# A DLRM tower on one core: two homes for the transposed rows, products in four blocks between the chunks, two picked tables, and SyncE rows in six tiles

## The chip, the cores and the metric

The kernel runs on one core of a Trainium2 chip. The metric is device microseconds of one execution: the median of the runs shown. Its engines are TensorE (PE in the profile, its weight loads PEld), VectorE (DVE), ScalarE (ACT), GpSimd (POOL) and SyncE (SP). Each works through its own instructions in order and waits on semaphores; a DMA is issued from the queue of SP, ACT or POOL.

## The reference

A batch of 2048 samples has 27 categorical features and 16 dense values. Each feature looks up a row of 128 floats in its own table (1000 to 125000 rows). All pairs of a sample's 27 rows give 351 inner products. The rows, the products and the dense values, 3823 numbers, go through three layers:

```python
e = jnp.stack([tbl_f[ids[:, f]] for f in range(27)], axis=1)      # 2048 x 27 x 128
inter = jnp.einsum('bfd,bgd->bfg', e, e)[:, triu_i, triu_j]       # 2048 x 351
h = jnp.concatenate([e.reshape(2048, -1), inter, dense_ctx], axis=1)
h = jnp.maximum(h @ W_top1 + b_top1, 0)                           # 3823 -> 512
h = jnp.maximum(h @ W_top2 + b_top2, 0)                           # 512 -> 256
return h @ W_top3                                                 # 256 -> 1
```

## The kernel before

The batch is cut into 16 tiles of 128 samples (`TILES`), and two tiles form a pair. All weights stay in SBUF. Every product with weights is taken in three passes, because float32 is split into a high half and a low half: high by high, high by low, low by high (`hi_passes`, `lo_pass`).

**Rows.** In a tile, 26 of the 27 features (`GATHERED`) come by gathers: POOL issues one indirect DMA per feature (`step` of the gpsimd program), which brings 128 rows into `rows[:, f, :]`, one sample per partition. There is one such place per feature, so the gather for the next tile waits until this tile's chunk has been transposed. The 26 features go in 7 chunks (`SIZES`, six of four and one of two; q counts them). In tiles 5, 9 and 13 (`SIDE_TILES`) one feature is not gathered by POOL: SP reads its 128 numbers into registers, 16 at a time, and issues one DMA per row (`fetch_side_rows`) into `side_rows`.

**The picked table.** Table 2 has 1000 rows and lies whole in SBUF, in halves (`table_hi`, `table_lo`). Its rows are taken by a product with one-hot columns: DVE compares the ids with row numbers (`make_hot`) and PE multiplies (`pick_rows`), four blocks of four multiplies for a pair of tiles, made during the odd tile ahead of the pair.

**A chunk.** PE transposes the chunk's rows into PSUM (`transpose_rows`). ACT rounds them to the high half (`embedding_hi`), DVE subtracts to get the low half (`embedding_lo`) and copies the unrounded values into `embT`, sorted by sample (`embedding_raw`). PE then multiplies both halves with the weights (`multiply_rows`, 12 multiplies of 512 columns for a chunk of four). There are two banks, and chunk q+2 is transposed after chunk q is multiplied.

**Products.** For each sample, PE multiplies its 27 columns of `embT` with themselves (`products`, 128 small multiplies per burst, two bursts). DVE turns the result into rows by sample (`products_by_sample`) and copies the pairs wanted, with the dense values, into `extra` (`extras`). PE transposes these three blocks (`transpose_extras`) and multiplies them (`multiply_extras`); ACT applies the first layer's maximum (`relu1`), PE transposes h1 (`transpose_h1`) and multiplies the second layer (`second_layer`), DVE does the last (`last_layers`).

**Order on PE.** It is written out by hand. Between two tiles (`between_tiles`) stand: burst 0, the last chunk's multiplies, the transposes of the next tile's chunk 0, the picked rows' multiplies, burst 1, the transposes of chunk 1. As `embT` exists once, the copies of the next tile's chunk 0 wait until both bursts are done. The layers of the tile before follow the chunks 0 to 3 of the next:

```python
after = {0: transpose_extras, 1: multiply_extras, 2: transpose_h1, 3: second_layer}
```

After the last tile (`after_the_last`) both bursts run in one go, 256 small multiplies, and then the rest in order. At the start, SP loads the weights pair by pair, ACT and DVE split them while tile 0 is under way; two pairs (`LATE`) are split in tile 1.

Of the kernel before, what the change touches and what calls it, by code (L numbers as in the profile page):

```python
# [7 lines left out]
F32 = mybir.dt.float32  # L8
# [5 lines left out]
P = 128  # L14
# [21 lines left out]
HOTS = len(PICKED) * TABLE_HOTS  # L36
# [18 lines left out]
BURSTS = 2  # L55

SIDE_TILES = [5, 9, 13]
SIDE = GATHERS - 1
SIDE_IDS_AT_ONCE = 16
TABLE_AFTER = [7]  # L60
# [47 lines left out]
def late_weights_after(n, q):  # L108

    return {(1, 1): [LATE], (1, 2): [LATE + 1]}.get((n, q), [])  # L110


def hots_in(tile, q):

    if tile.t == 0:
        return [(0, q - 2)] if 2 <= q < 2 + HOTS else []
    return [(tile.pair + 1, q - 1)] if tile.parity == 1 and 1 <= q <= HOTS and tile.t + 1 < TILES else []

# [5 lines left out]

def gathers_of(t, q):

    return [f for f in CHUNKS[q] if not (f == SIDE and t in SIDE_TILES)]

# [6 lines left out]
def build(nc, ids, pick_ids, side_ids, dense, tables, picked_tables, weights, b2, w3, out):  # L135
    with ExitStack() as ctx:
# [27 lines left out]
        embT = sb("embT", [P, P, FEATURES])  # L164
# [11 lines left out]
        pick_ids_sb = [sb(f"pick_ids_sb{k}", [P, TILES // 2, PAIR], I32) for k in range(len(PICKED))]  # L176
        side_ids_sb = sb("side_ids_sb", [1, len(SIDE_TILES) * P], I32)
        side_rows = sb("side_rows", [P, DIM])
# [7 lines left out]
        h1 = prod[:, :H1]  # L186
        extra = sb("extra", [P, EXTRAS])
        second_hi = sb("second_hi", [P, H1], F32R)
        second_lo = sb("second_lo", [P, H1], F32R)
        h2 = sb("h2", [P, H2])  # L190
# [11 lines left out]
        def second_bank(n):  # L202

            return misc if n < TILES else trans[0]
# [13 lines left out]
        table_hi_ready = sem("table_hi_ready")  # L218
        table_lo_ready = sem("table_lo_ready")
# [39 lines left out]
        def _(sp):  # L259
            def load_pick_ids(first, end, k):  # L260
                sp.dma_start(pick_ids_sb[k][:, first:end, :], pick_ids[k, first:end].partition_broadcast(P)
                             ).then_inc(pick_ids_loaded[k], 16)

# [7 lines left out]
            def load_table(k):  # L271
                load_pick_ids(0, 1, k)
                sp.dma_start(table_raw[k][:, :, :], picked_tables[k].rearrange("p (b d) -> p b d", b=ROW_BLOCKS)
                             ).then_inc(table_loaded[k], 16)
# [3 lines left out]
            for j in range(W_PAIRS):  # L278
                load_weights(j)
                if j in TABLE_AFTER:  # L280
                    load_table(TABLE_AFTER.index(j))
# [5 lines left out]
            def fetch_side_rows(i):  # L287
                if i >= 1:

                    sp.wait_ge(transposed, tile_of(SIDE_TILES[i - 1]).chunks(NQ - 1))  # L290
                for at in range(0, P, SIDE_IDS_AT_ONCE):
                    numbers = side_ids_sb[0:1, i * P + at:i * P + at + SIDE_IDS_AT_ONCE]
                    loads, found = nc.values_load_multi_w_load_instructions(
                        numbers, engines=[mybir.EngineType.SP], min_val=0, max_val=tables[SIDE].shape[0] - 1)
                    for p, row in enumerate(found):
                        sp.dma_start(side_rows[at + p:at + p + 1, :], tables[SIDE][bass.ds(row, 1), :]
                                     ).then_inc(side_loaded[i], 16)

            for k in range(len(PICKED)):
                load_pick_ids(1, TILES // 2, k)  # L300
# [10 lines left out]
        def _(pool):  # L311
# [8 lines left out]
            def step(tile, prev, n):  # L320
# [6 lines left out]
                for q, features in enumerate(CHUNKS):  # L327
# [13 lines left out]
        def _(act):  # L341
# [9 lines left out]

            def split_table(k):
                act.wait_ge(table_loaded[k], 16)
                nc.scalar.copy(table_hi[k][:, :, :], table_raw[k][:, :, :]).then_inc(table_hi_ready, 1)

            def pick_halves_hi(pair):
# [5 lines left out]
                nc.scalar.copy(pick_hi[:, :], picks).then_inc(pick_hi_ready, 1)  # L362

            def embedding_hi(tile, q, n):
                width = len(CHUNKS[q]) * P
# [6 lines left out]
                if n >= 1 or q >= 2:  # L372
# [24 lines left out]
            def step(tile, prev, n):  # L397

                before = {2: extras_hi, 3: relu1, 4: h1_hi}
                if n == 0:  # L400
                    split_weights(0)
# [424 lines left out]
```

## Time and profile before

| what | value |
|---|---|
| median of 3 runs (range) | 545.14 us (545.11 to 546.5) |
| the profiled execution, its own time | 545.62 us |
| its span | 543.8 us |
| mean granted TensorE clock | 0.997 |
| PE, DVE, ACT, POOL busy | 501.3, 252.3, 120.0, 394.1 us |
| POOL's gathers | 413, first start 2.9 us, last 520.9 us |

The span runs from the first to the last instruction of the program on the core. Times in the rows are microseconds from its start unless ns is written. An engine's busy time does not say whether it sets the end; the chain of waits, followed back from the last instruction, and the idle time in front of an instruction do.

### The profile page before, as it was taken

The page shows a single profiled execution, that of the slowest core. Times are in us where ns is not written, and L with a number is a line of the kernel's source. Part 1 is how long each engine was busy: PE and PEld are TensorE (multiplying, and loading weights), DVE is VectorE, ACT ScalarE, POOL GpSimd, SP SyncE. Part 2 cuts the span into 40 slices and gives each one's busy share as a digit, 9 for nine tenths or more (in the row PEclk, how much of TensorE's full clock was granted, in tenths as well). Part 3 has the DMA queues.
Part 4 walks back from the last instruction along what each step waited for, and adds up shares of the span by engine and source line. Part 5 has one row for each costly group of instructions (what it writes and reads, how often), then busy time and mean ns, then how long its engine had stood idle before and what let it go on. Part 6 is the DMA issues. An engine that isn't in the chain of part 4 may idle for free.

```text
span 543.8 us, 16318 instructions
## 1 busy us (share of the span) xinstructions
PE 501.3 (92%) x6384; PEld 407.5 (75%) x6384; DVE 252.3 (46%) x491; ACT 120.0 (22%) x214; POOL 394.1 (72%) x420
## 2 busy tenths in 40 slices
PE   0699999999999999999999999998999999999886
PEld 0477888878777787877877788787877778777674
DVE  2785735453352544335453452635335254433433
ACT  4983302112120111211112121211212011121211
POOL 6777777777777777777777777777777777777720
PEclk9989999999999999999999999999999999999999
DMA  8785122122221222222222222212122221222200
GB/s 281 253 260 178 51 55 57 54 57 55 55 53 53 54 55 57 55 57 53 53 57 56 56 54 54 54 53 59 54 58 55 55 52 53 55 54 55 54 25 2
DMA packets 17662, 38.89 MB, mean 72 GB/s; under 512 B 7650, under 2 KB 8675, under 8 KB 17587
## 3 DMA queue, kind: packets, MB, share of 16 engines
q0 software_dynamic: 13216, 27.09, 18.7%
q1 hardware_dynamic: 4370, 10.78, 6.0%
q8 instruction: 50, 0.82, 0.6%
q14 instruction: 26, 0.21, 0.1%
HBM read 37.83 MB, written 0.01 MB: 70 GB/s over the span
## 4 chain that ended last, share of the span: by engine, by line
POOL 53%; PE 24%; issue 18%; DMA 3%; DVE 1%; ACT 0%; POOLq 0%; DVEq 0%
POOL rows L332 53%; PE acc L606 6%; PE acc L610 5%; PE acc L607 5%; DMA rows<-table,ids_sb 3%; PE gram L676 2%; PE trans L602 2%; PE picks L626 1%; PE picks L625 1%; PE misc L714 0%; DVE prod L504 0%; PE misc L607 0%; PE misc L606 0%; PE misc L610 0%; DMA ids_sb<-ids 0%
## 5 line engine op out<-in xcount | busy, mean ns | idle before, releaser
L332 POOL DMA_INDIRECT rows<-table,ids_sb x413 | 393.3, 952 | 126.9 <-issue 122.8
L606 PE MATMUL acc<-w_hi,emb_hi 128*128 128x512 f32 x416 | 175.2, 421 | 0.2
L610 PE MATMUL acc<-w_hi,emb_lo 128*128 128x512 f32 x416 | 165.7, 398 | 0.0
L607 PE MATMUL acc<-w_lo,emb_hi 128*128 128x512 f32 x416 | 165.0, 397 | 0.0
L494 DVE TENSOR_TENSOR emb_lo<-trans,emb_hi 128x512 fp32r<-128x512 f32 (+1 forms) x112 | 73.0, 652 | 186.1 <-ACT emb_hi L375 186.1
L375 ACT CAST emb_hi<-trans 128x512 fp32r<-128x512 f32 (+1 forms) x112 | 62.4, 557 | 254.2 <-PE trans L602 203.3
L602 PE MATMUL trans<-ident,rows 128*128 128x128 f32 x413 | 66.9, 281 | 30.4 <-DMA rows<-table,ids_sb 29.9
L610 PEld LDWEIGHTS acc<-w_hi,emb_lo 128*128 128x128 f32 x416 | 78.7, 189 | 19.2
L606 PEld LDWEIGHTS acc<-w_hi,emb_hi 128*128 128x128 f32 x416 | 79.1, 190 | 15.4 <-DVE emb_lo L494 0.4
L607 PEld LDWEIGHTS acc<-w_lo,emb_hi 128*128 128x128 f32 x416 | 79.2, 190 | 14.3
L485 DVE COPY embT<-trans 128x512 f32<-128x512 f32 (+1 forms) x112 | 73.3, 654 | 20.9 <-PE trans L602 19.8
L602 PEld LDWEIGHTS trans<-ident,rows 128*128 128x128 f32 x413 | 47.7, 142 | 43.4 <-DMA rows<-table,ids_sb 25.9
L676 PEld LDWEIGHTS gram<-embT 128*27 128x27 f32 x4096 | 45.1, 104 | 24.4 <-issue 22.5
L676 PE MATMUL gram<-embT 128*27 128x27 f32 x4096 | 54.7, 193 | 7.2 <-issue 3.3
L504 DVE STREAM_TRANSPOSE prod<-gram 128x864 f32<-128x864 f32 x16 | 31.1, 1947 | 27.2 <-PE gram L676 27.2
L529 DVE TENSOR_TENSOR second_lo<-misc,second_hi 128x512 fp32r<-128x512 f32 x16 | 11.1, 692 | 31.7 <-ACT second_hi L395 31.7
L389 ACT ACTIVATE prod<-acc 128x512 f32<-128x512 f32 x16 | 9.6, 598 | 62.0 <-PE acc L610 62.0
L454 DVE TENSOR_SCALAR hot<-pick_ids_sb,row_number 128x256 fp32r<-128x256 int32 x64 | 21.2, 374 | 0.0
L606 PE MATMUL acc<-w_hi,second_hi 128*128 128x512 f32 x48 | 19.2, 399 | 0.6 <-ACT second_hi L382 0.6
L607 PE MATMUL acc<-w_lo,second_hi 128*128 128x512 f32 x48 | 19.1, 397 | 0.0
L395 ACT CAST second_hi<-misc 128x512 fp32r<-128x512 f32 x16 | 9.4, 587 | 43.0 <-PE misc L714 43.0
L350 ACT CAST w_hi<-w_raw 128x1024 fp32r<-128x1024 f32 x16 | 16.7, 1047 | 0.0
(63 smaller groups left out, 333.3 us busy)
## 6 DMA issues: line engine op xcount, KB each, us to landing
w_raw<-weights SPq DMA_DIRECT2D x16, 512.0 KB, 5.0
rows<-table,ids_sb POOLq DMA_INDIRECT x413, 2.5
side_rows<-table SPq DMA_DIRECT2D x384, 0.5 KB
pick_ids_sb<-pick_ids SPq DMA_DIRECT2D x1, 896.0 KB
table_raw<-table SPq DMA_DIRECT2D x1, 512.0 KB, 7.3
ids_sb<-ids SPq DMA_DIRECT2D x1, 195.0 KB, 2.6
pick_ids_sb<-pick_ids SPq DMA_DIRECT2D x1, 128.0 KB
b_sb<-b SPq DMA_DIRECT2D x1, 128.0 KB, 4.3
```

The lines of the kernel that those rows point to most:

```text
L332: nc.gpsimd.indirect_dma_start(rows[:, f, :], None, tables[f], bass.IndirectOffsetOnAxis(ap=ids_sb[:, tile.t * GATHERS + f:tile.t * GATHER ...
L350: nc.scalar.copy(w_hi[:, 2 * j:2 * j + 2, :], w_raw[:, 2 * j:2 * j + 2, :]).then_inc(w_hi_ready, 1)
L375: nc.scalar.copy(emb_hi[b][:, :width], trans[b][:, :width]).then_inc(hi_ready, 1)
L454: nc.vector.tensor_scalar(hot[g % 2][:, b, :], pick_ids_sb[k][:, pair, :], row_number[:, row:row + 1], None, ALU.is_equal).then_inc(hot_re ...
L485: nc.vector.tensor_copy(embT[:, :, f0:f0 + count], trans[b][:, :count * P].rearrange("d (f s) -> d s f", f=count)).then_inc(raw_ready, 1)
L494: nc.vector.tensor_tensor(emb_lo[b][:, :width], trans[b][:, :width], emb_hi[b][:, :width].bitcast(F32), ALU.subtract).then_inc(lo_ready, 1)
L504: nc.vector.transpose(prod[:, :].rearrange("p (f g) -> p g f", g=FEATURES), gram[:, :, 0:FEATURES].rearrange("p s g -> p g s")).then_inc(p ...
L602: last = nc.tensor.transpose(trans[tile.bank(q)][:, a * P:(a + 1) * P], of, ident[:, :])
L606: nc.tensor.matmul(into, hi, weight_hi, start=first, stop=False)
L607: nc.tensor.matmul(into, hi, weight_lo, start=False, stop=False)
L610: return nc.tensor.matmul(into, lo, weight_hi, start=False, stop=final)
L676: last = nc.tensor.matmul(gram[BLOCK32 * c:BLOCK32 * c + FEATURES, s, 0:FEATURES], e, e, start=True, stop=True)
```

## The change

- `embT` exists twice, one for even and one for odd tiles. The copies of a tile's chunk 0 wait for the products of two tiles ago.
- The products are made in four blocks of 64: blocks 0 and 1 stand after chunks 5 and 6 of the tile itself, blocks 2 and 3 after chunks 0 and 1 of the next. `between_tiles` goes; the chunks of neighbouring tiles run on in one order.
- DVE turns the products at chunk 3. The extras are transposed at chunk 2 and multiplied at chunk 3, h1 is transposed at chunk 4, the second layer is multiplied at chunk 5, and the last layers are done at chunk 0 of the tile after that. `h2` moves into a part of `prod`.
- Table 7 is kept in SBUF too, and its rows are picked in the pairs 2, 4, 6 and 7 (tiles 4, 5, 8, 9, 12 to 15); in the other tiles they are gathered. The ids for picking are loaded pair by pair, from ACT's queue. Hot blocks stand at the chunks 1, 2, 4 and 5, two at each where two tables are picked.
- SP brings rows in six tiles (3, 5, 7, 9, 11, 13) with two buffers, and reads the numbers without bounds.
- The SBUF set aside for POOL's DMA descriptors is given as 4096 bytes per partition (`dynamic_dma_scratch_size`); before, no size was given.

```diff
-PICKED = [2]
-GATHERED = [f for f in range(FEATURES) if f not in PICKED]
-ORDER = GATHERED + PICKED
+PICKED = [7, 2]
+SECOND = [2, 4, 6, 7]
+GATHERED = [f for f in range(FEATURES) if f not in PICKED] + PICKED[:1]
+ORDER = GATHERED + PICKED[1:]
+PICKED_AT = FEATURES - len(PICKED)
-BURSTS = 2
+BURSTS = 4
-SIDE_TILES = [5, 9, 13]
-SIDE = GATHERS - 1
+SIDE_TILES = [3, 5, 7, 9, 11, 13]
+SIDE = PICKED_AT - 1
+SIDE_BUFFERS = 2
...
+def picked_in(pair):
+    return [0, 1] if pair in SECOND else [1]
...
+        pair, slots = tile.pair + 1, [1, 2, 4, 5]
...
+def rows_of(t, q):
+    return [f for f in CHUNKS[q] if not (f >= PICKED_AT and t // 2 in SECOND)]
...
-        embT = sb("embT", [P, P, FEATURES])
+        embT = [sb(f"embT{b}", [P, P, FEATURES]) for b in range(2)]
...
             def fetch_side_rows(i):
-                if i >= 1:
-                    sp.wait_ge(transposed, tile_of(SIDE_TILES[i - 1]).chunks(NQ - 1))
+                if i >= SIDE_BUFFERS:
+                    sp.wait_ge(transposed, tile_of(SIDE_TILES[i - SIDE_BUFFERS]).chunks(NQ - 1))
...
                     loads, found = nc.values_load_multi_w_load_instructions(
-                        numbers, engines=[mybir.EngineType.SP], min_val=0, max_val=tables[SIDE].shape[0] - 1)
+                        numbers, engines=[mybir.EngineType.SP])
...
+            def load_pick_ids(pair, k):
+                if pair >= 1:
+                    act.wait_ge(hot_ready, hots_before(pair) * HOT_BLOCKS)
+                act.dma_start(pick_ids_sb[k][:, :], pick_ids[k, pair].partition_broadcast(P)
+                              ).then_inc(pick_ids_loaded[k], 16)
...
-                if q == 0 and n >= 1:
-                    dve.wait_ge(gram_ready, tile.t)
+                if q == 0 and tile.t >= 2:
+                    dve.wait_ge(gram_ready, tile.t - 1)
...
-                for q in range(NQ):
-                    if prev is not None and q in before:
-                        before[q](prev, n)
...
+                for q in range(NQ - 1):
+                    if prev is not None and q == 3:
                         products_by_sample(prev, n)
                         extras(prev, n)
+                    embedding_lo(tile, q)
+                    if prev is not None and q == 4:
+                        extras_lo(prev, n)
+                    embedding_raw(tile, q)
...
+                    if n >= 2 and q == 0:
+                        last_layers(tile_of(n - 2))
...
-            def between_tiles(tile, prev, n):
-                products(prev, n, 0)
-                multiply_rows(prev, NQ - 1, n - 1)
-                transpose_rows(tile, 0, n)
-                multiply_picks(prev, n)
-                products(prev, n, 1)
-                transpose_rows(tile, 1, n)
...
+            def last_chunks(tile, prev, n):
+                multiply_rows(tile, NQ - 2, end=1)
+                products(tile, 0)
+                products(tile, 1)
+                second_layer(prev, n)
+                products(tile, 2)
+                products(tile, 3)
+                multiply_rows(tile, NQ - 2, first=1)
+                multiply_rows(tile, NQ - 1)
...
+                for q in range(NQ if n < TILES - 1 else NQ - 2):
+                    multiply_rows(tile, q)
+                    for pair, k, part, count in hots_in(tile, q):
+                        pick_rows(pair, k, part, count)
+                    if q == NQ - 1:
+                        multiply_picks(tile)
+                    if prev is not None:
+                        if q == 0:
+                            products(prev, 2)
+                        if q == 1:
+                            products(prev, 3)
+                        if q == 3:
+                            multiply_extras(prev, n)
+                        if q == 5:
+                            second_layer(prev, n)
+                    if q >= NQ - 2:
+                        products(tile, q - (NQ - 2))
+                        transpose_rows(following, q - (NQ - 2))
+                    else:
+                        if n == TILES - 1 and q == NQ - 3:
+                            multiply_picks(tile)
+                        transpose_rows(tile, q + 2)
+                    if prev is not None and q == 2:
+                        transpose_extras(prev, n)
+                    if prev is not None and q == 4:
+                        transpose_h1(prev, n)
+                if n == TILES - 1:
+                    last_chunks(tile, prev, n)
...
-    nc = bacc.Bacc("TRN2", target_bir_lowering=False, num_devices=1)
+    nc = bacc.Bacc("TRN2", target_bir_lowering=False, num_devices=1, dynamic_dma_scratch_size=4096)
```

## Rows read from the trace of the kernel before

**Rows 1.** The page: engines' busy time, the chain's shares, two groups of DVE.
```profile
PE 501.3 (92%) x6384; PEld 407.5 (75%) x6384; DVE 252.3 (46%) x491; ACT 120.0 (22%) x214; POOL 394.1 (72%) x420
...
POOL 53%; PE 24%; issue 18%; DMA 3%; DVE 1%; ACT 0%; POOLq 0%; DVEq 0%
...
L494 DVE TENSOR_TENSOR emb_lo<-trans,emb_hi 128x512 fp32r<-128x512 f32 (+1 forms) x112 | 73.0, 652 | 186.1 <-ACT emb_hi L375 186.1
...
L504 DVE STREAM_TRANSPOSE prod<-gram 128x864 f32<-128x864 f32 x16 | 31.1, 1947 | 27.2 <-PE gram L676 27.2
```

**Rows 2.** One line's instructions, the gathers: ns min/median/max, first and last start.
```profile
L332 POOL DMA_INDIRECT rows<-table,ids_sb x413: 940/944/1923, 2.9 to 520.9; - x138
...
DMA to landing us min/median/max: 2.4/2.5/7.1
```

**Rows 3.** POOL in order of time, the last gathers: start, us, what, idle before.
```profile
519.61 0.95 POOL L332 DMA_INDIRECT rows<-table,ids_sb  x1 [0.30 <-issue]
520.86 0.94 POOL L332 DMA_INDIRECT rows<-table,ids_sb  x1 [0.30 <-issue]
```

**Rows 4.** Who waited for whom: us in total, times, the longest.
```profile
PE trans L602 <- DMA rows<-table,ids_sb: 29.9, 21, 11.5
...
POOL rows L332 <- PE trans L602: 2.7, 9, 0.3
```

**Rows 5.** PE in order of time, the last tile.
```profile
520.88 0.66 PE L602 MATMUL trans<-ident,rows 128*128 128x128 f32 x4
521.29 0.48 PE L606 MATMUL acc<-w_hi,emb_hi 128*128 128x512 f32 x1
...
524.17 0.40 PE L606 MATMUL acc<-w_hi,pick_hi 128*128 128x512 f32 x1
...
524.87 0.38 PE L602 MATMUL trans<-ident,rows 128*128 128x128 f32 x2
...
526.58 1.77 PE L676 MATMUL gram<-embT 128*27 128x27 f32 x189
530.27 0.76 PE L676 MATMUL gram<-embT 128*27 128x27 f32 x67 [1.92 <-issue]
...
533.87 0.49 PE L692 MATMUL misc<-ident,extra 128*128 128x128 f32 x3
```

**Rows 6.** PE in order of time, a hot block's end and a chunk of two.
```profile
266.63 0.28 PE L626 MATMUL picks<-hot,table_lo 128*128 128x256 f32 x1
266.75 0.38 PE L602 MATMUL trans<-ident,rows 128*128 128x128 f32 x2
...
268.37 0.39 PE L606 MATMUL acc<-w_hi,emb_hi 128*128 128x512 f32 x1
```

**Rows 7.** PE's weight loads in order of time, two bursts of products.
```profile
269.86 1.01 PEld L676 LDWEIGHTS gram<-embT 128*27 128x27 f32 x81 [0.37 <-issue]
271.07 0.55 PEld L676 LDWEIGHTS gram<-embT 128*27 128x27 f32 x47 [0.20 <-issue]
...
274.38 1.01 PEld L676 LDWEIGHTS gram<-embT 128*27 128x27 f32 x100 [0.36 <-issue]
...
276.38 0.31 PEld L602 LDWEIGHTS trans<-ident,rows 128*128 128x128 f32 x3
```

**Rows 8.** POOL and DVE in order of time, the split of the picked table.
```profile
28.03 1.92 POOL L332 DMA_INDIRECT rows<-table,ids_sb  x1 [0.30 <-issue]
...
27.92 1.22 DVE L438 TENSOR_TENSOR table_lo<-table_raw,table_hi 128x1024 fp32r<-128x1024 f32 x1
```

**Rows 9.** SP's lines, one batch of 16 rows, and the loads of the run.
```profile
L293 SPq FUSED_REGOPS  x16: 147/147/152, 204.4 to 208.2; - x16
...
L293 SPq TENSOR_LOAD <-side_ids_sb x24: 1133/1223/1264, 47.3 to 416.9; - x24
...
L296 SPq FUSED_REGOPS  x16: 37/37/42, 208.5 to 215.0; - x16
...
L296 SPq DMA_DIRECT2D side_rows<-table x16: 224/224/270, 208.6 to 215.1; - x16
```

More of the change, by code:

```diff
@@ L186, in build @@
         h1 = prod[:, :H1]
+        h2 = prod[:, H1:H1 + H2]
         extra = sb("extra", [P, EXTRAS])
@@ L447, in make_hot @@
                 if part == 0:
-                    dve.wait_ge(pick_ids_loaded[k], 16 if pair == 0 else 32)
+                    loads = sum(k in picked_in(p) for p in range(pair + 1))
+                    dve.wait_ge(pick_ids_loaded[k], 16 * loads)
                 if count >= 2:
@@ L453, in make_hot @@
                     row = part * HOT_BLOCKS + b
-                    nc.vector.tensor_scalar(hot[g % 2][:, b, :], pick_ids_sb[k][:, pair, :], row_number[:, row:row + 1],
+                    nc.vector.tensor_scalar(hot[count % 2][:, b, :], pick_ids_sb[k][:, :], row_number[:, row:row + 1],
                                             None, ALU.is_equal).then_inc(hot_ready, 1)
@@ L545, in step @@
             def step(tile, prev, n):
-                before = {2: extras_lo, 4: h1_lo}
+                if tile is None:
+                    last_layers(tile_of(prev.t - 1))
+                    products_by_sample(prev, n)
+                    extras(prev, n)
+                    extras_lo(prev, n)
+                    h1_lo(prev, n)
+                    last_layers(prev)
+                    return
                 if n == 0:
@@ L577, in step @@
                         if q == 2:
-                            split_table(0)
+                            split_table(1)
                     for j in late_weights_after(n, q):
                         split_weights(j)
-                    if tile is not None:
-                        for pair, g in hots_in(tile, q):
-                            make_hot(pair, g)
+                    if n == 2 and q == 3:
+                        split_table(0)
+                    for pair, k, part, count in hots_in(tile, q):
+                        make_hot(pair, k, part, count)
+                q = NQ - 1
+                embedding_raw(tile, q)
+                if picks_taken_after(tile, q):
+                    pick_raw(tile)
+                if prev is not None:
+                    h1_lo(prev, n)
+                embedding_lo(tile, q)
+                if picks_taken_after(tile, q):
+                    pick_halves_lo(tile.pair)
+                if n == 0:
+                    for j in weights_after(q):
+                        split_weights(j)
             over_unrolled(dve, step)
@@ L624, in pick_rows @@
                     row = part * HOT_BLOCKS + b
-                    nc.tensor.matmul(into, table_hi[k][:, row, :], hot[g % 2][:, b, :], start=row == 0, stop=False)
-                    last = nc.tensor.matmul(into, table_lo[k][:, row, :], hot[g % 2][:, b, :], start=False,
+                    nc.tensor.matmul(into, table_hi[k][:, row, :], hot[count % 2][:, b, :], start=row == 0, stop=False)
+                    last = nc.tensor.matmul(into, table_lo[k][:, row, :], hot[count % 2][:, b, :], start=False,
@@ L652, in multiply_rows @@
                     pe.wait_ge(h1_ready, tile.t - 1)
                 pe.wait_ge(lo_ready, tile.chunks(q))
-                for a, f in list(enumerate(CHUNKS[q]))[first:end]:
+                features = rows_of(tile.t, q)
+                for a, f in list(enumerate(features))[first:end]:
                     part = slice(a * P, (a + 1) * P)
@@ L821 @@
     build(nc, ap["ids"], ap["pick_ids"], ap["side_ids"], ap["dense"], [ap[f"table{f}"] for f in GATHERED],
-          [ap[f"table{f}"] for f in PICKED], ap["weights"],
+          [ap[f"picked{f}"] for f in PICKED], ap["weights"],
           ap["b2"], ap["w3"], out)
```

262 lines of the change are left out of this document (123 added, 139 removed).

## The prediction
> **What bounds the kernel now.** I read the page first: PE is busy for 92% of the span, POOL for 72%, yet the chain that ended last lies on POOL for 53% and on "issue" for 18% [rows 1]. "Issue" is POOL's pause between two gathers, so the next view was POOL's own line: 413 gathers from 2.9 to 520.9 us [rows 2], one every 1.25 us with 0.94 of work in it (519.61 to 520.86 [rows 3]), and only 2.7 us of waiting for PE in the run [rows 4]. POOL never rests; it is the pacemaker. PE is close behind: from 11.5 us on it waits only some 18 us for gathers (29.9 less the first 11.5 [rows 4]). So I need both sums, per tile of 128 samples.
>
> POOL: 413/16 x 1.257 (518.0/412 [rows 2]) = 32.4 us.
> PE: a chunk of four rows is 3.29 (520.88 to 524.17 [rows 5]): 0.41 up to the first of 12 multiplies, 2.88 for these; six make 19.7. A multiply in a stream is 0.233 (three in 0.70 to 524.87). The chunk of two is 1.62 (266.75 to 268.37 [rows 6]). Extras: three transposes at 0.11 ((0.49-0.27)/2 [rows 5]) and nine multiplies, 2.4; h1 transposes 0.4; second layer 12 x 0.12 [rows 6] = 1.4; picked rows 0.7; hot blocks 16 x 0.12 per pair of tiles = 0.95 per tile. The two bursts of 128 products last 1.8 (269.86 to 271.07+0.55) and 2.0 (274.38 to 276.38 [rows 7]); entering and leaving a burst is 0.1 to 0.2 more, an estimate from what the multiplies after transposes lose (2.88-12x0.233 = 0.08 [rows 5]) on either side; 4.0 together. Sum 31.2, 1.2 less than POOL. That is the slack the change has.
>
> **The change, part by part.**
>
> *Gathers.* 16 x 26 = 416 rows; 8 now come by picking and 6 by SyncE instead of 3, so 402 instead of 413: 11 x 1.25 = 13.75 us off POOL's end. Each tile costs 25.1 x 1.257 = 31.6.
> The second table needs one more subtraction of its low half on DVE. The one that exists, 1.22 us at 27.92, lies on a gather that took 1.92 instead of 0.94 [rows 8], so the second costs POOL between 0 and 1.2; I take 0.6. The last gather then starts at 520.9-13.75+0.6 = 507.7.
>
> *The scratch of POOL's descriptors, 4096 bytes instead of the default.* No row shows what POOL does when it is full. Two gathers are under way at a time (2.5 us to land at a pitch of 1.25 [rows 2, 3]), at most six (7.1). Between 0 and one landing per gather (1.25 more, 500 us); I take 0, because no step of the pitch appears anywhere in 413 gathers beyond those that lie on DVE work.
>
> *Picking eight tiles.* Four pairs more: 64 multiplies at 0.12 = 7.5 us on PE, less eight transposes, 0.9. DVE makes 32 more pairs of hot rows; it is 46% busy [rows 1], and the two buffers only hold it back until PE has used the block before, which is a chunk earlier. Its selections are needed a chunk later. 0, and about 1 us per chunk if that cover went.
>
> *Products in four blocks.* Now 4 x 64. What a block costs is the open size. From below: the last burst ran 189 in 1.77, (1.77-0.19)/188 = 8.4 ns each [rows 5], so 0.54. From above: half of today's bursts, 0.90 to 1.00 [rows 7]. In those, the first 81 and 100 weight loads take 1.01 us and 0.20 us of idle stands only behind the 81 [rows 7]: a block of 64 ends before that. At 1.01/100 to 1.01/81 per load it takes 0.65 to 0.80; I take 0.65, which is nearest to the longer row of loads. With 0.2 for entering and leaving, four make 3.4 per tile against 4.0.
>
> PE's new sum: 31.2 - 0.95 + 1.4 (twelve tables' worth of hot blocks over 16 tiles) - 4.0 + 3.4 = 31.0. POOL's is 31.6. POOL still leads, by 0.6 per tile and some 8 us over the run.
>
> *Two homes, and layers two chunks later.* The copies of the next tile no longer wait for the burst. What is late next: DVE now waits for the fourth block ahead of chunk three's low half, and behind that wait stand the transposition of the products, 1.95, three copies, and the low half, 0.65 [rows 1], for which PE waits. PE meanwhile has a chunk (3.29), four transposes and three of the extras, about 4.1. So 1.5 us are left for the copies: hidden; gone, it costs at most some tenths per tile. H1, second layer and last layers each follow their producer by a chunk.
>
> *Id loads on ACT's queue.* Twelve issues, behind a wait for hot rows that DVE finished a chunk before. Queued behind it is the high half of the next tile's chunk 0, which PE wants about 3 us later (chunk of two, picked rows, a block). ACT is busy 22% [rows 1]. 0.
>
> *SyncE rows in six tiles.* A batch of 16 rows today: a load of 1.2, 16 checks of the number (204.4 to 208.2, 0.25 each), 16 issues (208.6 to 215.1) [rows 9], 12.0 in all. Without bounds the checks have nothing to do: 8.0 a batch, 64 per tile. From 48 us on, as now (47.3 [rows 9]), the six land by 114, 178, 242, 306, 370 and 434. The last is wanted when POOL has done 352 gathers, 2.9 + 352 x 1.257 + 2.5 = 448. Hidden, with 14 us to spare.
>
> *Path to the end.* Tile 15's last chunk has one gathered row, so the chunk before is complete with the last gather but one: 507.7 - 1.25 + 2.5 = 508.95, and chunk 4 at 503.95. From there PE has four transposes, three of the extras, a chunk and the extras' nine multiplies: 0.41 + 0.33 + 2.88 + 2.1 = 5.7, so chunk 5 is transposed at 509.7 instead of 520.88 [rows 5]: 11.2 earlier.
> Then, to the last extras' transposes: before 533.87 - 520.88 = 13.0 [rows 5]. After: chunk 4's multiplies 3.29, six for picked rows 1.4, five transposes 0.55, three multiplies 0.9, 128 products 1.8 + 0.2, the second layer of tile 14 that stood elsewhere 1.4 + 0.1, 128 products 1.9, twelve multiplies 2.9: 14.4. The break of 1.92 in today's burst of 256 [rows 5] goes, a second layer and a picked row come. From there to the end nothing changes, 543.8 - 533.87 = 9.9.
> Span: 509.7 + 14.4 + 9.9 = 534.0. The profiled execution took 545.62, 1.8 beyond its span, and stands 0.5 above the median of 545.14; so 535.8 against the profiled run and **535.3** against the median, 1.8% less.
>
> A rule that speaks against one step: the bursts' gaps. today's bursts show idle of 0.20 us behind 81 loads and a break of 1.92 behind 189 products [rows 5, 7], while no chunk of multiplies shows any. The Trainium skill (Runtime: NRT & Kernel Launch, Instruction fetch mechanics) says that an engine's instructions are refilled in blocks of 256 and that crossing a block is mostly hidden. By that rule crossings go with the count of instructions, not with how the products are cut, and the gaps would stay; whether these gaps are such crossings no row shows. The second rival is what it would do here.
>
> **Rivals.**
>
> *SyncE is too late (slower).* Place: the transposes of the last chunk in tiles 3 to 13. Price: whatever the row takes beyond 64 us per tile, six times, less the 14 to spare. It decides from 66.3 us per tile, 18 ns per row of 500. An unbounded number may need one more address step; the one before each issue takes 37 ns of a pitch of 0.43 for three instructions (6.5/15 [rows 9]), so with its pause some 0.08: 74 us per tile, the sixth landing 46 later than wanted. PE itself stands some 4 behind POOL there, so the end moves by about 40: 575. If the 147 ns step before each check stayed (0.19 with its pause), 88 us per tile and about 660. For it: the margin is 4%. Against: the 16 steps of 147 ns all end before the first issue of their batch [rows 9], apart from the address steps, so they belong to the check.
>
> *PE becomes the bound.* If the gaps stay as many per product, a block takes 0.9 to 1.0, PE has 32.0 to 32.4 per tile against 31.6, and over 14 tiles it falls 6 to 11 behind, of which POOL's lead of a tile's start takes some 2: 539 to 544, near 541. For it: every burst shows a gap, and the margin is 0.15 per block. Against: no idle comes in the first 64 loads of the two bursts shown.
>
> *POOL slower with the small scratch.* From 34 ns per gather (13.75/402) nothing is left; at 0.1 per gather 562. Nothing in the rows speaks for it.
>
> *The rows do come out, but the end is shorter.* With no loss from the table and no gap in the last blocks, 533.
>
> **How the numbers follow.** Forecast (POOL leads, 532 to 538) 0.63; PE bound 0.20, with one part in six of it within 0.3% of before; SyncE late 0.09; scratch 0.03; something on DVE or ACT in PE's way, at up to 0.6 per tile 536 to 545, 0.05. A measurement of this kernel tells 0.3%, 1.6 us, from no change. Faster 0.63 + 0.165 + 0.025 = 0.82, same 0.05, slower 0.13. The range runs from 531 to 544: it takes in the whole of the PE-bound case and leaves out the late SyncE and the scratch. For the forecast alone it is 532 to 538.
>
> **What would show it.** Gathers 402, still 1.25 apart, the last at about 507.7. Blocks of 64 that last 0.6 to 0.7 and PE still waiting for gathers, by some 20 us; if that wait falls to the first tile's and blocks last 0.9, the second rival holds. SyncE: a batch every 8.0 us, the last row issued near 432, and no wait of a transpose for the side rows. Chunk 5 of tile 15 transposed at 509.7 and 24.3 from there to the end. The prediction is wrong if POOL's pitch differs, if the transposes of a side tile wait, or if PE's wait ends on DVE's low halves instead of on gathers.

## The result and the profile after

The changed kernel takes 539.64 us in the median of four executions (537.51 to 540.74), against 545.82 for the kernel before beside it (545.11 to 546.82): ratio 0.9881, 95% interval 0.9845 to 0.9917. On the 545.14 us of before that is 538.7 (536.7 to 540.6). The forecast was 535.3: the kernel is faster, inside the range of 531 to 544, but about 3 us of the forecast gain of 9.8 are missing. The profiled execution is the quickest of the four: 537.51, span 535.9, where 535.8 and 534.0 were forecast. No trace shows the other three, so the trace accounts for 1.9 us of the miss, and the experiments' ratios have to speak for the rest.

The page of the changed kernel: engines' busy time, then the chain that ended last.
```profile
PE 504.4 (94%) x6440; PEld 414.2 (77%) x6440; DVE 264.1 (49%) x524; ACT 120.5 (22%) x215; POOL 381.7 (71%) x409
...
PE 81%; POOL 11%; issue 4%; DMA 3%; ACT 0%; DVE 0%; POOLq 0%; DVEq 0%
```
Before, POOL had 53% of the chain and PE 24% [rows 1]. Now PE has 81%. The waits say the same (us in total, times, longest):
```profile
PE trans L653 <- DMA rows<-table,ids_sb: 22.9, 10, 13.5
PE acc L658 <- issue: 2.0, 1, 2.0
...
POOL rows L351 <- DMA ids_sb<-ids: 3.6, 1, 3.6
POOL rows L351 <- PE trans L653: 1.8, 6, 0.3
```
PE's waits for gathers fell from 21 to 10 [rows 4], and 13.5 of the 22.9 us is the start. The last of the ten, of 0.55 us, lies in tile 3:
```profile
129.54 0.65 PE L653 MATMUL trans<-ident,rows 128*128 128x128 f32 x4 [0.55 <-DMA rows<-table,ids_sb]
```
POOL never stands still for PE: its six waits are no longer than its usual 0.30 between gathers. So POOL runs at its own pace all the time, and PE at its own from 130 us on. Two lines among the waits are new: POOL's first wait, 3.6 instead of 1.3, and a wait on "issue" of 2.0 in PE's multiplies.

The gathers of the changed kernel (ns min/median/max, first and last start) and, of its last tile, PE in order of time:
```profile
L351 POOL DMA_INDIRECT rows<-table,ids_sb x402: 940/945/1184, 5.2 to 507.4; - x134
```
```profile
510.06 0.60 PE L653 MATMUL trans<-ident,rows 128*128 128x128 f32 x4
...
516.02 1.27 PE L726 MATMUL gram<-embT 128*27 128x27 f32 x128
...
518.83 0.21 PE L726 MATMUL gram<-embT 128*27 128x27 f32 x1
519.40 1.26 PE L726 MATMUL gram<-embT 128*27 128x27 f32 x127 [0.36 <-issue]
520.58 0.49 PE L657 MATMUL acc<-w_hi,emb_hi 128*128 128x512 f32 x1
523.12 0.49 PE L658 MATMUL acc<-w_lo,emb_hi 128*128 128x512 f32 x1 [2.05 <-issue]
...
525.79 0.49 PE L742 MATMUL misc<-ident,extra 128*128 128x128 f32 x3
```
These lines answer to [rows 2, 5]. The forecast's sum against them, in the profiled execution:

| stretch | forecast | measured |
|---|---|---|
| POOL's first gather starts | 2.9 | 5.15 |
| first to last gather | 504.8 | 502.26 |
| last gather to chunk 5's transposes | 2.0 | 2.64 |
| from there to the end (the tail) | 24.3 | 25.8 |
| span | 534.0 | 535.9 |

Two of the errors nearly cancel, so the agreement within 2 us is partly luck. Three stretches came out longer than forecast, and each has its own cause; the experiments take them one by one.

### The profile page after: what moved, and what is told of

It reads as the page before. It is cut to its first block, busy times and chain, and to the rows that moved or that the text cites. A ratio compares the mean times of both kernels' runs of the same rounds, so it can differ in the third digit from the quotient of the medians.

```text
span 535.9 us, 16901 instructions
## 1 busy us (share of the span) xinstructions
PE 504.4 (94%) x6440; PEld 414.2 (77%) x6440; DVE 264.1 (49%) x524; ACT 120.5 (22%) x215; POOL 381.7 (71%) x409
## 4 chain that ended last, share of the span: by engine, by line
PE 81%; POOL 11%; issue 4%; DMA 3%; ACT 0%; DVE 0%; POOLq 0%; DVEq 0%
PE acc L657 18%; PE acc L661 18%; PE acc L658 18%; POOL rows L351 11%; PE trans L653 9%; PE gram L726 8%; DMA rows<-table,ids_sb 2%; PE picks L675 2%; PE picks L676 2%; PE misc L657 1%; PE misc L764 1%; PE misc L661 1%; PE misc L658 1%; PE misc L742 1%; DMA ids_sb<-ids 1%
## 5 line engine op out<-in xcount | busy, mean ns | idle before, releaser
L351 POOL DMA_INDIRECT rows<-table,ids_sb x402 | 380.9, 948 | 125.8 <-issue 120.4
L533 DVE TENSOR_TENSOR emb_lo<-trans,emb_hi 128x512 fp32r<-128x512 f32 (+2 forms) x112 | 71.8, 641 | 188.4 <-ACT emb_hi L402 188.4
L661 PE MATMUL acc<-w_hi,emb_lo 128*128 128x512 f32 x408 | 162.3, 398 | 0.0
L402 ACT CAST emb_hi<-trans 128x512 fp32r<-128x512 f32 (+2 forms) x112 | 61.5, 550 | 338.7 <-PE trans L653 331.4
L653 PE MATMUL trans<-ident,rows 128*128 128x128 f32 x402 | 66.6, 286 | 23.5 <-DMA rows<-table,ids_sb 22.9
L657 PEld LDWEIGHTS acc<-w_hi,emb_hi 128*128 128x128 f32 x408 | 77.7, 190 | 13.5
L524 DVE COPY embT<-trans 128x512 f32<-128x512 f32 (+2 forms) x112 | 72.6, 648 | 12.5 <-PE trans L653 12.5
L495 DVE TENSOR_SCALAR hot<-pick_ids_sb,row_number 128x256 fp32r<-128x256 int32 x96 | 30.9, 377 | 10.9 <-PE picks L676 10.9
L675 PE MATMUL picks<-hot,table_hi 128*128 128x256 f32 x96 | 24.2, 282 | 0.0
L676 PE MATMUL picks<-hot,table_lo 128*128 128x256 f32 x96 | 24.2, 280 | 0.0
L676 PEld LDWEIGHTS picks<-hot,table_lo 128*128 128x128 f32 x96 | 18.1, 188 | 1.4
L675 PEld LDWEIGHTS picks<-hot,table_hi 128*128 128x128 f32 x96 | 18.0, 188 | 1.4
```

Of the source, the lines that this page charges most:

```text
L351: nc.gpsimd.indirect_dma_start(rows[:, f, :], None, tables[f], bass.IndirectOffsetOnAxis(ap=ids_sb[:, tile.t * GATHERS + f:tile.t * GATHER ...
L402: nc.scalar.copy(emb_hi[b][:, :width], trans[b][:, :width]).then_inc(hi_ready, 1)
L524: nc.vector.tensor_copy(embT[tile.parity][:, :, features[0]:features[0] + count], trans[b][:, :count * P].rearrange("d (f s) -> d s f", f= ...
L533: nc.vector.tensor_tensor(emb_lo[b][:, :width], trans[b][:, :width], emb_hi[b][:, :width].bitcast(F32), ALU.subtract).then_inc(lo_ready, 1)
L653: last = nc.tensor.transpose(trans[tile.bank(q)][:, a * P:(a + 1) * P], of, ident[:, :])
L657: nc.tensor.matmul(into, hi, weight_hi, start=first, stop=False)
```

## The experiments

Each ran beside the kernel before on the same chip, four to twelve executions each. Ratios are to before, the column "us" is the ratio times 545.14. Not all rows come from one chip, so they are compared by their ratios.

| kernel | gathers | median, us | ratio (95%) | us |
|---|---|---|---|---|
| changed kernel | 402 | 539.64 | 0.9881 (0.9845 to 0.9917) | 538.7 |
| later ids | 402 | 537.80 | 0.9851 (0.9832 to 0.9869) | 537.0 |
| tail apart | 402 | 539.03 | 0.9871 (0.9854 to 0.9888) | 538.1 |
| fewer gathers | 387 | 534.54 | 0.9784 (0.9763 to 0.9805) | 533.4 |
| the same, blocks of 128 | 387 | 538.27 | 0.9858 (0.9836 to 0.9881) | 537.4 |
| half the products | 402 | 537.36 | 0.9863 (0.9840 to 0.9887) | 537.7 |
| order alone | 413 | 549.09 | 1.0068 (1.0045 to 1.0090) | 548.8 |
| order and side rows | 410 | 544.51 | 0.9987 (0.9972 to 1.0001) | 544.4 |
| the same, later ids | 410 | 542.35 | 0.9942 (0.9922 to 0.9961) | 542.0 |
| six picked tiles, seven side tiles | 403 | 535.14 | 0.9815 (0.9791 to 0.9838) | 535.1 |
| 32 transposes ahead | 402 | 537.07 | 0.9845 (0.9823 to 0.9867) | 536.7 |
| 64 transposes ahead | 402 | 535.87 | 0.9825 (0.9803 to 0.9847) | 535.6 |
| later ids, 32 transposes | 402 | 533.90 | 0.9777 (0.9753 to 0.9802) | 533.0 |

**Which engine paces: less work for POOL, less for PE.**
```diff
-    return [f for f in rows_of(t, q) if not (f == SIDE and t in SIDE_TILES)]
+    return [f for f in rows_of(t, q) if not (f == SIDE and t in SIDE_TILES) and not (f == 0 and t >= 1)]
```


> The changed kernel without the gathers of row 0 in tiles 1 to 15 (387 instead of 402; PE transposes the row of tile 0 again, so all of PE's work stays). It takes 15 x 1.25 = 18.8 us of work off POOL. Forecast's theory (POOL paces, PE has 31.0 us per tile): the end comes 0.6 x 15 = 9 us earlier, 530 to 531. Theory P (PE paces from the first tiles on, at about 31.4 us per tile): only PE's last pauses behind tile 1 go, some 3 us: 536 to 538, and PE waits for no gather after tile 1.

```diff
-                        if q == 0:
+                        if q == 0 and n == 1:
                             products(prev, 2)
-                        if q == 1:
+                        if q == 1 and n == 1:
                             products(prev, 3)
...
-                if burst == BURSTS - 1:
+                if burst == (1 if 1 <= tile.t < TILES - 1 else BURSTS - 1):
                     last.then_inc(gram_ready, 1)
```


> The changed kernel without the third and fourth block of products in tiles 1 to 14 (their half of the products is left as it was; gathers, picks and multiplies stay). It takes 14 x 2 x 0.96 = 27 us of work off PE. Theory B (PE and POOL are now balanced to 0.1 us per tile, so neither alone is worth much): POOL's last gather stays at 507 to 508 and only what PE lags behind it goes, 1 to 3 us: 536.5 to 538.5. Theory P (PE alone paces): 15 us or more off, under 525.

Taking 18.8 us off POOL gives 5.3 by the ratios, taking 27 off PE gives 1.0. The first lies between what the forecast's theory said (530 to 531) and what theory P said (536 to 538), at 534.5; the second is as theory B said. The traces side with theory P in the first: with 387 gathers PE's last wait for one ends at 24.9 us, tile 4 starts 2.66 us earlier than in the changed kernel (143.54 instead of 146.20) and tile 15 only 2.96. The two spans differ by 3.74; where the rest of the 5.3 lies no trace shows. With the gathers out of the way PE's own pace can be read: the first transposes of tile 3 and of tile 15, in the changed kernel and then in the one with 387 gathers.
```profile
111.69 0.66 PE L653 MATMUL trans<-ident,rows 128*128 128x128 f32 x4
...
489.53 0.66 PE L653 MATMUL trans<-ident,rows 128*128 128x128 f32 x4
```
```profile
109.62 0.63 PE L653 MATMUL trans<-ident,rows 128*128 128x128 f32 x4
...
486.57 0.66 PE L653 MATMUL trans<-ident,rows 128*128 128x128 f32 x4
```
(489.53-111.69)/12 = 31.49 us per tile, and 31.41 with POOL out of the way. POOL's pace over the same twelve tiles goes from the first gather of tile 3 to that of tile 15, in the changed kernel:
```profile
103.28 0.95 POOL L351 DMA_INDIRECT rows<-table,ids_sb  x1 [0.30 <-issue]
...
477.41 0.95 POOL L351 DMA_INDIRECT rows<-table,ids_sb  x1 [0.31 <-issue]
```
(477.41-103.28)/12 = 31.18. So here PE is the slower by 0.3 us per tile and falls 3.7 behind POOL. Little of that reaches the end, because POOL was ahead: chunk 5 of the last tile is transposed 2.64 after the last gather, where POOL alone imposes 2.0 (508.12 to 510.13 with half the products). With half the products the page's chain goes back to POOL, and PE waits for gathers again (PE's first line of waits, then the chain):
```profile
PE trans L653 <- DMA rows<-table,ids_sb: 40.8, 33, 13.8
```
```profile
POOL 65%; issue 21%; PE 10%; DMA 2%; ACT 0%; POOLq 0%; DVE 0%; DVEq 0%
```
What this shows: the forecast's lead of POOL, 0.6 per tile, was not there. From tile 4 on PE sets the pace, as the second rival said, but by 0.3 per tile and not by 0.4 to 0.8. Over the whole run the two engines come out level to 0.6 us, so work taken off one of them brings much less than its own length.

**What cutting the products costs.** The kernel with 387 gathers, and in it
```diff
-BURSTS = 4
+BURSTS = 2
...
-                        if q == 0:
-                            products(prev, 2)
-                        if q == 1:
-                            products(prev, 3)
```
with two blocks of 128 in the last tile as well.

> As the run with 387 gathers, and the products in two blocks of 128 behind chunks 5 and 6 instead of four of 64. PE is the bound in both, so the difference is what the cutting costs PE. Forecast's terms (0.65 + 0.2 a block of 64; 2.0 a block of 128): 0.6 us per tile more than with four blocks, about 9 us longer. Theory I (the pauses in the products go with the count of instructions; cutting adds only the entering and leaving of a block, 0.2 each): 0.4 us per tile less, some 6 us shorter.

Blocks of 128 are 4.0 us slower by the ratios: the forecast's sign, under half its size; theory I falls. Counted over both traces from 60 us on, a block of 128 takes 1.89 us from its first record to the next instruction (30 blocks) and a block of 64 0.80 (56 blocks); the shortest are 1.20 and 0.67. So a block without a pause costs what I took (0.65), and small blocks do lose less to pauses; but the pauses do not vanish. Away from both ends the pace with blocks of 128 is (492.07-111.70)/12 = 31.70 per tile against 31.41, so 0.28, about the 4.0 over the run. (In the tail of its profiled execution the granted TensorE clock stood at the lower of its two levels, 1.2 instead of 2.4 GHz, from 526.0 to 529.4 us, behind the last products and a pause of 2.04; the multiplies there came 0.43 us apart instead of 0.23. This lies outside the pace.) Two neighbouring blocks of the changed kernel, PE in order of time:
```profile
365.87 0.74 PE L726 MATMUL gram<-embT 128*27 128x27 f32 x64
366.54 0.66 PE L653 MATMUL trans<-ident,rows 128*128 128x128 f32 x4
...
369.93 0.85 PE L726 MATMUL gram<-embT 128*27 128x27 f32 x64
370.70 0.66 PE L653 MATMUL trans<-ident,rows 128*128 128x128 f32 x4
```
The first block is followed after 0.67, the second after 0.77; over 57 blocks of the changed kernel the mean is 0.816, and only 14 are free of a pause. What makes these short pauses no run shows. To that comes 0.094 ahead of a block (0.327 between the last multiply and the first product instead of 0.233).

**The first ids.** The changed kernel's first microseconds: the issues of SP and ACT, and POOL's first gather.
```profile
0.76 0.42 SPq L296 DMA_DIRECT2D ids_sb<-ids  x1
0.76 0.39 ACTq L375 DMA_DIRECT2D pick_ids_sb<-pick_ids  x1
...
5.15 1.10 POOL L351 DMA_INDIRECT rows<-table,ids_sb  x1 [3.57 <-DMA ids_sb<-ids]
```
ScalarE's load of pick ids, 128 KB, now leaves in the same instant as the 13 KB of the first gather ids. Before, the first gather started at 2.9 [rows 2]. The test moves one line:
```diff
                 if n == 0:
-                    load_pick_ids(0, 1)
                     split_weights(0)
                     split_weights(1)
+                    load_pick_ids(0, 1)
```


> The changed kernel with ScalarE's first load of pick ids issued behind its first two weight splits (about 10 us) instead of at 0.76 us, beside SyncE's load of the first gather ids. Theory S (the early load delays the first ids, and with them POOL and PE): the first gather starts at 2.9 us instead of 5.15 and PE's first transpose at 11.5 instead of 13.5; since PE has hardly a pause after tile 1, the whole run moves: 2.0 us less, 535.5 in the profiled execution against 537.51, the median from 539.6 to 537.6. Rival N (the first ids are late for another reason, such as the new small scratch or chance): first gather at 5.1, time within 0.5 us of the changed kernel.

> The run with 410 gathers (one picked table, side rows in six tiles), which POOL paces, with ScalarE's first load of pick ids behind its first weight splits. Theory S: the first gather starts 2.5 us earlier (2.9 instead of 5.49) and the end comes 2.2 to 2.6 us earlier, 542.0 against 544.5: the early load costs a POOL-paced kernel its whole delay. Rival (tile 0 is paced by the weights, so that a later start is made good there): within 0.7 us.

The first gather comes at 2.89 and 2.76 us. Where POOL paces (410 gathers), the whole delay comes back: 2.5 us by the ratios, and in the trace the last gather is at 516.19 instead of 518.77. In the changed kernel itself the ratios give 1.6 us, and their intervals overlap; in its profiled execution PE starts 2.12 us earlier than in the changed kernel's, the second tile 1.0 earlier, the third 0.6 later, and chunk 5 of the last tile stands at 510.0 in both: two early gathers were stretched by 0.87 and 0.55 us, where the changed kernel's longest stretch is 0.24, and behind them PE sets the pace. Rival N falls by the start times; how much of the 2.12 is kept is seen only together with the next fault, below.

**Order, side rows, second table.**
```diff
-SECOND = [2, 4, 6, 7]
+SECOND = []
...
-SIDE_TILES = [3, 5, 7, 9, 11, 13]
+SIDE_TILES = [5, 9, 13]
```


> The changed kernel with one picked table and side rows in tiles 5, 9, 13 only: 413 gathers as before, but the new homes, blocks and order (the second table is still loaded and split, for nothing). Forecast's theory (only the count of gathers moves POOL's end): the last gather at 520 to 522, the end no earlier than before, 545 to 548. Rival O (the order gives something by itself, because PE no longer makes POOL or VectorE wait): under 543.

The second of the two edits left out:

> The changed kernel with one picked table, side rows in six tiles: 410 gathers. POOL paces here by either theory (PE has some 31.0 us per tile without the second table's blocks, POOL 25.6 x 1.25 = 32.1): 3 x 1.25 = 3.75 us less than the run with 413 gathers, 542 to 544; so the eight tiles of the second table give the changed kernel 3 to 5 us, not the 10 that eight gathers are worth on POOL, because PE takes over.

The new order by itself is slower than before, by 3.7 us, somewhat more than I expected; rival O falls. Its gathers are as many and as dense as before (1.25 apart) but the first starts at 5.64, and the last at 523.48 instead of 520.86 [rows 3], so 2.6 of the 3.7 us are the late start. The three gathers that SyncE takes over give 4.4 us by the ratios (3.75 expected), and the second table's eight 5.8, more than the 3 to 5 expected and less than their 10. So the change is +3.7 - 4.4 - 5.8 = -6.5.

**The pause in the tail.** The rows of the last tile above show two pauses on "issue": 0.36 after 129 records of products, 2.05 after 257 records (256 products and a multiply). (The second layer's 12 records, which stand between the two bursts in every kernel here, are left out of these counts.) They lie 128 records apart, and each record has a weight load beside it, so 256 instructions. First I tried to thin the products out:
```diff
                 products(tile, 0)
+                multiply_rows(tile, NQ - 2, first=1, end=2)
                 products(tile, 1)
                 second_layer(prev, n)
                 products(tile, 2)
+                multiply_rows(tile, NQ - 2, first=2, end=3)
                 products(tile, 3)
-                multiply_rows(tile, NQ - 2, first=1)
+                multiply_rows(tile, NQ - 2, first=3)
```


> The changed kernel with the four blocks of the last tile parted by three multiplies each, instead of two blocks of two back to back around a second layer. Theory D (the idle of 2.05 us behind the last products comes from 256 short instructions taken too fast, one after another): it shrinks to under 0.5 and the time falls by 1.2 (then VectorE's transposition of the products, 1.9 and three copies, is what the extras wait for) to 2.0 us. Rival C (such idle goes with the count of instructions, wherever they stand): 2 us of idle stays somewhere between 516 and 526 us and the time moves by less than 0.5.

PE in order of time, the last block of that run, and the extras:
```profile
522.41 0.69 PE L726 MATMUL gram<-embT 128*27 128x27 f32 x59
523.98 0.25 PE L726 MATMUL gram<-embT 128*27 128x27 f32 x5 [0.89 <-issue]
...
526.70 0.55 PE L742 MATMUL misc<-ident,extra 128*128 128x128 f32 x3 [0.88 <-DVE extra L558]
```
The pause stands after 3 x 64 + 59 products and 6 multiplies, again 257 records; it is smaller, but the products end later, VectorE is late with the extras, and nothing is gained (0.5 us, within the intervals). Neither theory had this right: thinning halves the pause, and the time does not move. To move the place alone, without touching the tail:
```diff
             pe.wait_ge(ident_ready, 1)
+            for _ in range(32):
+                nc.tensor.transpose(trans[0][:, :P], ident[:, :], ident[:, :])
```


> The changed kernel with 32 transposes of the identity, whose result nobody reads, on PE ahead of its first wait (64 instructions, some 4 us of the 13.5 in which PE waits anyway). Every later instruction of PE stands 64 places further on; no other work is moved. Theory C (the 2.05 us of idle in the tail comes where PE's stream of instructions reaches a fixed boundary while it runs short instructions): the idle of 1.8 to 2.05 behind the last products moves to another place or falls below 1, and the tail from chunk 5's transposes shrinks from 25.8 to about 24; if so 1 to 2 us less in all. Theory D (the 256 fast records by themselves bring it): 1.8 to 2.05 us at the same place, tail 25 to 26, time within 0.7 us.

With `range(64)`:

> As the run with 32 transposes ahead, with 64 (128 instructions, some 8 us of the 13.5). Theory C: the idle in the tail at a third place or below 1 us, other than with 0 and with 32. Theory D: again 1.8 to 2.05 us behind the last products.

PE in order of time, the last products and the extras with 32, then with 64 transposes ahead:
```profile
518.00 1.27 PE L728 MATMUL gram<-embT 128*27 128x27 f32 x128
...
520.82 1.00 PE L728 MATMUL gram<-embT 128*27 128x27 f32 x97
522.45 0.42 PE L728 MATMUL gram<-embT 128*27 128x27 f32 x31 [0.63 <-issue]
...
525.70 0.49 PE L744 MATMUL misc<-ident,extra 128*128 128x128 f32 x3
```
```profile
517.89 1.27 PE L728 MATMUL gram<-embT 128*27 128x27 f32 x128
...
520.70 0.74 PE L728 MATMUL gram<-embT 128*27 128x27 f32 x65
521.86 0.72 PE L728 MATMUL gram<-embT 128*27 128x27 f32 x63 [0.42 <-issue]
...
525.41 0.49 PE L744 MATMUL misc<-ident,extra 128*128 128x128 f32 x3
```
128 + 97 = 225 = 257 - 32 and 128 + 65 = 193 = 257 - 64: the pause comes at the same place in the count of instructions, whatever stands there, and inside the products it costs 0.4 to 0.6 instead of 2.05. The tail shrinks from 25.8 to 23.8 and 23.6 us. Theory D falls. The run with half the products agrees: 28 blocks less are 28 x 128 = 14 x 256 instructions, and its pause of 1.8 us stands where it stood. The Trainium skill (Runtime: NRT & Kernel Launch, Instruction fetch mechanics) says that instructions are fetched in blocks of 256 and that crossing a block is mostly hidden. The spacing agrees with the first half, to the instruction; the second half does not hold for this tail.

The trace shows what PE waits for there. The page counts the packets of kind "instruction" (packets, MB, share), here in the changed kernel and then with half the products:
```profile
q8 instruction: 51, 0.84, 0.7%
```
```profile
q8 instruction: 37, 0.61, 0.5%
```
14 packets go with the 14 x 256 instructions of PE, so q8 carries PE's instructions, 256 to a packet. Every long pause of a tail, in all 14 runs, ends 1.2 to 1.6 us after such a packet has landed, and 2.2 to 2.9 us after it has started. In the changed kernel the packet runs from 520.45 to 521.76, PE has nothing more to do from 521.07 on and goes on at 523.12; with 32 transposes ahead the packet runs from 520.24 to 521.12, PE works until 521.82 and goes on at 522.45. So in the tail PE waits for its own instructions, and the price is what is left of these 2.2 to 2.9 us when the work in hand runs out. The short pauses inside the blocks of 64 are something else: ahead of those over 0.1 us in the changed kernel the last packet landed 0.7 to 16 us before.

In time the two runs are 2.0 and 3.0 us below the changed kernel by the ratios, both with overlapping intervals, the second by 0.0002. Their profiled executions, spans 535.8 and 535.5, reach chunk 5 of the last tile about 2 us later than that of the changed kernel did, so the gain shows in the medians, not in a comparison of single spans. One side effect: PE runs the 32 transposes from 1.5 to 6.6 us and then waits, and the granted TensorE clock is at the lower level from 11.1 to 21.3 us, in the changed kernel from 24.1 to 27.5. Tile 1 starts at 46.23 instead of 49.19, so no loss from it shows.

**Two ways to a faster kernel.**
```diff
-SECOND = [2, 4, 6, 7]
+SECOND = [2, 4, 6]
...
-SIDE_TILES = [3, 5, 7, 9, 11, 13]
+SIDE_TILES = [3, 5, 7, 9, 11, 13, 15]
```
and the later ids:

> The changed kernel with ScalarE's first ids later, the second table picked in six tiles instead of eight, and side rows in seven tiles (3 to 15) instead of six: 403 gathers, and 1.65 us of work less on PE (two pairs' blocks of 0.95 each, less two transposes). Theory B (PE leads POOL by about 0.1 us per tile): a little faster than with the later ids alone (537.8), 535.5 to 537. Rival: seven side tiles are too many for SyncE (63 us each from 48 on, the last landing near 491, wanted at 505): if it is late, over 540.

It came to 535.1, as expected, and SyncE is not late. But theory B does not get the credit: chunk 5 of the last tile is transposed at 509.58, hardly earlier than with the later ids alone (509.98), while the tail is 23.8 us instead of 25.1: its count of instructions is another, and the pause of 1.8 is not there (0.64 inside the products). The next run separates the two:

> The changed kernel with both repairs that leave its work as it is: ScalarE's first load of pick ids behind its first weight splits, and 32 unread transposes ahead on PE. Picks, gathers and side rows are as in the changed kernel. If the two faults (the late first ids, 1.6 to 2 us; the idle in the tail, 1.3 to 2 us) are all that stands between it and the run with six picked tiles and seven side tiles (535.1), it comes to 534.5 to 536. If the trade of picks for gathers counts by itself (PE 1.65 us less work, as theory B had it), it stays at 536.5 or more. In the tail the idle stands again inside the last products, after 97 records, at 0.6 us.

533.9 us, below the expected 534.5 to 536, 5.7 us (1.0%) below the changed kernel by the ratios, intervals apart; the pause stands after 97 records, 0.65 us. With 402 gathers and all eight picked tiles it is no slower than the run with the trade (the intervals overlap by 0.1%). So the trade of picks for gathers shows no gain, and the two faults are worth more than what the forecast missed. On top of the later ids the 32 transposes give 4.0 us by the ratios, on top of the transposes the later ids give 3.7, each with intervals apart. That is more than each gave alone (2.0 and 1.6), and the tail explains only 1.3 of the 4.0 (25.1 to 23.8); what the rest is no run shows. This version beats both kernels.

## Why the prediction was right and wrong

- *Gathers, pace and scratch: right.* 402 gathers, median pitch 1.249 us in both traces, so the smaller scratch costs nothing that shows; the last started at 507.4 (507.7 forecast). This hid two errors. POOL started 2.2 us late, and it lost 1.4 us to stretched gathers where I had carried over 3.35 and added 0.6 for the second table: the split of the first table stretched one gather by 0.24 here and by 0.98 before [rows 8], by where it happened to fall; the split of the second table stretched none.
- *"Id loads on ACT's queue: 0": failed.* I asked what is queued behind the twelve issues, not what the first runs beside. It costs POOL's first gather 2.2 us; 2.5 us of time where POOL paces, about 1.6 here.
- *Blocks of 64: the mis-sized term.* 0.65 + 0.2 = 0.85 was taken; it is 0.816 + 0.094 = 0.91, since pauses come in blocks of 64 too. "No idle in the first 64 loads of the two bursts shown" [rows 7] was a reading of two bursts out of 32. Four blocks are 0.24 per tile; PE's whole is 31.41 against 31.0. Most of the other 0.17 comes from a mean: the forecast spread twelve tables' hot blocks over 16 tiles, but ten of them fall into the tiles 3 to 14, at 1.9 us each 1.6 per tile instead of 1.4. In the same way POOL has 25.1 gathers per tile over the run but 299/12 = 24.9 in these tiles, 31.18 us. So POOL's lead of 0.6 was not there; in these tiles PE is 0.3 slower. The second rival named the right place, and by the sign that the prediction gave for it (PE's wait for gathers falls to the first tile's; here 1.3 us are left after the start of tile 1) its mechanism is the one seen; its price (32.0 to 32.4 per tile) was too high, and its range of 539 to 544 holds the median of 539.64 by its edge, not the profiled 537.51.
- *"The break of 1.92 in today's burst of 256 goes": failed.* It stood 128 records further on, behind the products, at 2.05. The break belongs to a place in the stream, where PE waits for its next instructions, not to a burst of 256. Without it, 25.8 - 2.05 = 23.75 would have been under the forecast 24.3.
- *SyncE: right.* SP's rows in the changed kernel (count, ns min/median/max, first and last start):
```profile
L316 SPq FUSED_REGOPS  x768: 37/37/46, 50.6 to 431.5; - x192
L316 SPq MOVE side_rows<-table x768: 29/29/29, 50.7 to 431.6; - x192
```
The step of 147 ns [rows 9] went with the checks; (431.6-50.7)/767 is 0.50 us a row, 63.6 per tile (64 forecast). The last row is issued at 431.6 (forecast landing 434), and no transpose waits for one.
- *Waits on VectorE hidden: right.* PE's list of waits holds none on VectorE's low halves.

## What to carry to other kernels

When a load moves to an idle queue, look at which transfers leave in the same microsecond, above all at the first one that every engine waits for. When the bound has 4% of slack, a change that moves work to the second engine needs its price per piece from many pieces, not from two, and the paces of two engines have to be taken over the same stretch. A pause on "issue" that reappears a fixed number of instructions from the start is a matter of place: a few unread instructions ahead, where the engine waits anyway, show it, and may be worth 2 us.

## What the runs showed of the hardware that was not expected

- PE's pauses on "issue" in the tail follow the count of instructions: 128 pairs of load and multiply apart, moved by exactly 32 and 64 records. Each ends 1.2 to 1.6 us after a packet of 256 instructions has landed. What one costs varies: 0.30 to 0.89 us inside the last products of ten runs, but 1.92 in the kernel before [rows 5], and 1.8 to 2.05 in the multiplies directly behind 256 products of five runs. What decides when a packet starts no run shows.
- Two loads issued at 0.76 us on two queues: the 13 KB that POOL waits for let its first gather start at 5.15 instead of 2.9 us. Which resource they share no run shows.
- With 402 gathers at the same pitch, the time from the first to the last is 502.3 to 504.7 us in the profiled executions: single gathers are stretched (to 1.18 us at most in the changed kernel, to 1.82 with the later ids); in the kernel before the longest of them lay on VectorE's work [rows 8].
